# Moving half of the tokens' routing into the expert blocks of a one-core attention and mixture layer

## The chip, the core and the metric

The kernel runs on one core of a Trainium2 chip. It is written by hand, with one instruction stream for each engine: TensorE (PE), VectorE (DVE), ScalarE (ACT), GpSimd (POOL) and SyncE (SP), which only issues DMAs. Streams meet through counting semaphores. The metric is device time in microseconds (us) of one launch.

## The reference, cut to what matters

```python
mod = silu(c) @ wmod                        # sa, ca, ga, sb, cb, gb for each of 8 batches
h = layernorm(x) * (1 + ca) + sa
x = x + ga * attention(h)                   # 8 batches x 512 tokens x 512, 16 heads, causal
h = layernorm(x) * (1 + cb) + sb
logits = clip(h @ gate_w.T, -50, 50)        # 4096 tokens, 8 experts
top_w, top_idx = top_k(logits, 2); rw = softmax(top_w)
# each expert is the dense W plus 4096 scattered values of its own:
ffn = h @ W.T + sum over the 2 chosen experts of rw * (h @ scattered_e.T)
x = x + gb * ffn
```

The kernel folds the dense part into each expert's 512x512 matrix, so that a token's result is the weighted sum of two products with whole matrices.

## The kernel before, in words

A tile is 128 tokens; there are TILES = 32 of them, four for each batch. Two halves (HALVES) of TH = 16 tiles are routed apart.

1. **Attention**, batch by batch. In the pairs of batch b + 1 GpSimd modulates the second norm of batch b and stores it to `h_d` (`modulate`, `store_tokens`), also scattering the experts' values into `table_d` in DRAM. For the last batch there is no next one, so `residual`, `statistics_x`, `newton_x`, `normalise_x` and the modulation come after attention.
2. **Table stage** (lines 424 to 464, 676 to 692, 882 to 898, 1266 to 1290, 1752 to 1821). The table is read in 16 pieces, (k, n) with k and n from 0 to 3, into four buffers `tab[n]`. For each piece: SP loads it (L430), GpSimd (n even, L681) or VectorE (n odd, L1756) adds the dense matrix, ScalarE copies the rounded high part into `ew` (`high_weights`, L884), VectorE subtracts it for the low part (`low_weights`, L1761). Then the buffer takes piece (k + 1, n), which SP issues after a wait on that low part. In the same stage SP loads the 32 tiles of `h_d` (L436, two behind each table piece in SP's queue), TensorE turns each (`turn`, four fp32 transposes, L1273), ScalarE copies it out (`turned`, L892), TensorE computes the logits (`logits`, L1281), and VectorE picks the best two of eight for four tiles at a time (`best_two`, L1775 to L1781).
3. **Routing.** VectorE makes masks of the choices (L1827 to L1834), TensorE ranks them (L1294 to L1301), VectorE computes each token's place in its expert's list (L1836 to L1855). For each tile and choice (32 in a half), `hots` makes two one-hot matrices (L1862, L1863) and `index` multiplies them (L1307), which gives the row numbers (`rows_of`, L1869) of each block of 128 places.
4. **Expert blocks.** NBLK = 78 blocks, NB = 39 in a half. For block j, GpSimd gathers 128 rows of `h_d` by an indirect DMA (`pick`, L697), TensorE turns them (`turn_rows`, L1318), ScalarE and VectorE make the high and low parts (L907, L1885), TensorE does 12 matmuls with the expert's matrix (`expert`, L925 to L927), ScalarE copies the result out (`result_of`, L912), SP stores it (L482). TensorE issues `turn_rows(j + 1)` ahead of `expert(j)`. The second half's `hots` and `index` run in blocks 0 to 7, four a block.
5. **Combining.** From block 45 on for the first half, after the last block for the second: GpSimd fetches each token's two results (`fetch`, L702), VectorE weighs and adds them (`weigh`, `add_token`), SP stores the output.

Every stream is in order: an instruction that waits holds all behind it. `need(engine, name, n)` waits until n events of that name have happened.

## Time and profile before

| | us |
|---|---|
| median of 3 runs | 2028.98 (2025.32 to 2033.61) |
| profiled execution, its own time | 2031.82 |
| profiled execution, span | 2030.0 |
| TensorE busy | 1814.3 (89%) |
| VectorE busy | 1389.2 (68%) |
| GpSimd busy | 1018.0 (50%) |
| ScalarE busy | 976.3 (48%) |

The span runs from the first to the last instruction of the profiled execution. Its own time is 1.82 us more, and 2.84 us above the median of the runs. Two stages matter here: the one between the end of attention (about 1571 us) and the first matmul of expert block 0, and the expert blocks, which end near 1971 us.

### The profile page before, as it was taken

To read this page: it belongs to the slowest core of one execution; us is meant where nothing else is said; L and a number is where in the kernel's file an instruction comes from. 1 tells how busy PE (TensorE), PEld (TensorE's weight loads), DVE (VectorE), ACT (ScalarE), POOL (GpSimd) and SP (SyncE) were. 2 spreads that over 40 slices of the span, in tenths; PEclk is the share of its full clock that TensorE was granted. 3 is DMA by queue.
4 is the path that set the end of the run, shared out by engine and by line. 5 is a ranking of instruction groups with operands and counts; after the bars stand their busy time and mean duration, and the time that the engine had idled before them with its cause. 6 is when DMAs were issued, how large, how long until landed. Compare 5 with 4: busy or idle time off the path is not lost.

```text
span 2030.0 us, 27428 instructions
## 1 busy us (share of the span) xinstructions
PE 1814.3 (89%) x8914; PEld 1505.3 (74%) x8914; DVE 1389.2 (68%) x2529; ACT 976.3 (48%) x1623; POOL 1018.0 (50%) x1124
## 2 busy tenths in 40 slices
PE   6879999999899999989999998999999577999980
PEld 6567777878788777877878787877787576888860
DVE  2556666887787687778768777877776666423548
ACT  1136565555556465646655565555555441333320
POOL 0024543575567457556745764574556421224645
PEclk9889998999899899989989999999999555999995
DMA  6536432324222332322332233123224642456988
GB/s 186 186 122 200 150 113 72 109 64 160 73 84 94 109 97 81 134 90 85 102 110 84 89 114 115 63 94 119 84 73 141 198 153 67 153 166 206 326 286 311
DMA packets 130025, 267.20 MB, mean 132 GB/s; under 512 B 15448, under 2 KB 40664, under 8 KB 129752
## 3 DMA queue, kind: packets, MB, share of 16 engines
q1 hardware_dynamic: 107648, 205.02, 30.1%
q0 software_dynamic: 22240, 60.44, 9.9%
q8 instruction: 76, 1.25, 0.2%
q14 instruction: 61, 0.50, 0.1%
HBM read 198.63 MB, written 66.79 MB: 131 GB/s over the span
## 4 chain that ended last, share of the span: by engine, by line
PE 56%; DVE 22%; issue 7%; ACT 6%; POOL 5%; DMA 2%; PEldq 0%; SPq 0%; DVEq 0%; POOLq 0%; ACTq 0%
PE ps L925 14%; PE ps L927 13%; PE ps L926 13%; PE ps L1064 4%; DVE arena L1475 3%; DVE small L1469 3%; ACT arena L726 3%; PE ps L1098 2%; DVE turning L1445 2%; DVE work L1503 2%; ACT arena L770 2%; PE ps L1318 2%; PE ps L1281 2%; DVE h1r L1565 1%; DVE arena L1456 1%
## 5 line engine op out<-in xcount | busy, mean ns | idle before, releaser
L925 PE MATMUL ps<-arena 128*128 128x512 f32 (+1 forms) x1280 | 502.8, 393 | 53.7 <-DVE arena L1456 17.5
L926 PE MATMUL ps<-arena 128*128 128x512 f32 (+1 forms) x1280 | 481.3, 376 | 0.0
L927 PE MATMUL ps<-arena 128*128 128x512 f32 (+1 forms) x1280 | 480.7, 376 | 0.0
L562 POOL TENSOR_TENSOR arena<-small,arena 128x512 fp32r<-128x512 f32 x192 | 261.7, 1363 | 334.0 <-ACT small L772 334.0
L770 ACT ACTIVATE arena<-small 128x512 fp32r<-128x512 f32 x320 | 201.9, 631 | 441.9 <-DVE small L1469 439.8
L925 PEld LDWEIGHTS ps<-arena 128*128 128x128 f32 x1280 | 247.0, 193 | 123.7 <-issue 47.0
L1469 DVE SCALAR_TENSOR_TENSOR small<-ps,con 128x512 f32<-128x512 f32 x320 | 218.8, 684 | 88.2 <-PE ps L1064 88.0
L927 PEld LDWEIGHTS ps<-arena 128*128 128x128 f32 x1280 | 246.3, 192 | 43.9
L926 PEld LDWEIGHTS ps<-arena 128*128 128x128 f32 x1280 | 247.6, 193 | 39.7 <-issue 3.6
L726 ACT ACTIVATE arena<-ps 128x512 fp32r<-128x512 f32 x292 | 171.5, 590 | 182.5 <-PE ps L927 103.8
L1064 PE MATMUL ps<-arena 128*128 128x512 f32 (+1 forms) x768 | 213.9, 361 | 0.0
L772 ACT ACTIVATE small<-small 128x512 f32<-128x512 f32 x320 | 202.3, 632 | 10.2
L778 ACT ACTIVATE ps<-ps,ratio 128x512 f32<-128x512 f32 x256 | 163.0, 653 | 25.8 <-PE ps L927 14.7
L558 POOL TENSOR_TENSOR turning<-turning 128x512 f32<-128x512 f32 x64 | 99.9, 1560 | 133.9 <-DVE turning L1445 133.9
L1503 DVE SCALAR_TENSOR_TENSOR work<-ps,rl,work 128x512 f32<-128x512 f32 x224 | 161.5, 741 | 2.1 <-PE ps L927 2.0
L1456 DVE TENSOR_TENSOR arena<-ps,arena 128x512 fp32r<-128x512 f32 x128 | 88.2, 689 | 102.0 <-ACT arena L726 101.7
L697 POOL DMA_INDIRECT work<-h_d,small x78 | 73.8, 946 | 164.2 <-PE ps L1318 120.9
L1064 PEld LDWEIGHTS ps<-arena 128*128 128x128 f32 x768 | 139.8, 195 | 21.3
L1885 DVE TENSOR_TENSOR h1r<-ps,h1r 128x512 fp32r<-128x512 f32 x78 | 53.9, 691 | 133.6 <-ACT h1r L907 133.6
L1475 DVE TENSOR_TENSOR arena<-small,arena 128x512 fp32r<-128x512 f32 x128 | 144.4, 1128 | 0.0
L925 PE MATMUL ps<-arena,h1r 128*128 x312 | 129.8, 416 | 0.1
L912 ACT ACTIVATE small<-ps 128x512 f32<-128x512 f32 x78 | 46.6, 598 | 166.4 <-PE ps L927 166.4
(238 smaller groups left out, 3506.1 us busy)
## 6 DMA issues: line engine op xcount, KB each, us to landing
arena<-head_o SPq DMA_DIRECT2D x56, 1024.0 KB, 4.9
hw<-head_w SPq DMA_DIRECT2D x64, 512.0 KB, 3.6
pair_d<-small SPq DMA_DIRECT2D x78, 256.0 KB, 2.5
work<-in_x SPq DMA_DIRECT2D x8, 1024.0 KB, 6.2
head_o<-arena SPq DMA_DIRECT2D x8, 1024.0 KB, 4.3
table_d<-zeros SPq DMA_DIRECT2D x4, 2048.0 KB, 11.7
work<-in_x POOLq DMA_DIRECT2D x8, 1024.0 KB, 6.8
x_d<-work SPq DMA_DIRECT2D x8, 1024.0 KB, 6.9
```

The costliest lines, as they stand in the source:

```text
L562: pool.tensor_tensor(prob[:, g, 1, :], expo[:, g, :], prob[:, g, 0, :].bitcast(F32), ALU.subtract).then_inc(s["e_lo_pool"], 1)
L726: act.activation(dst, src, ACT.Copy).then_inc(s[done], 1)
L770: act.activation(prob[:, g, 0, :], clipped[:, g, :], ACT.Exp, scale=SCALE).then_inc(s["e_hi"], 1)
L772: act.activation(expo[:, g, :], clipped[:, g, :], ACT.Exp, scale=SCALE).then_inc(s["e32"], 1)
L778: act.activation(OP[t % 2], OP[t % 2], ACT.Copy, scale=ratio[:, u, t // 2, t % 2:t % 2 + 1]).then_inc(s["scaled"], 1)
L925: pe.matmul(o, wgt(0), act_(0), start=first, stop=False, skip_group_check=held)
L926: pe.matmul(o, wgt(1), act_(0), start=False, stop=False, skip_group_check=held)
L927: return pe.matmul(o, wgt(0), act_(1), start=False, stop=last, skip_group_check=held)
L1064: mm = pe.matmul(o, kr[:, k, keys], qs[:, u, 2, :, q0:q0 + n], start=False, stop=(k == 1))
L1469: V.scalar_tensor_tensor(out=clipped[:, g, :].rearrange("p (h n) -> p h n", n=n), in0=SB[(u + g) % 2].rearrange("p (h n) -> p h n", n=n), ...
L1475: V.tensor_tensor(prob[:, g, 1, :], expo[:, g, :], prob[:, g, 0, :].bitcast(F32), ALU.subtract).then_inc(s["e_lo"], 1)
L1503: V.scalar_tensor_tensor(out=acc[:, t, :], in0=OP[n % 2], scalar=by, in1=acc[:, t, :], op0=ALU.mult, op1=ALU.add).then_inc(s["o_add"], 1)
```

## The change

The first half's 16 tiles are turned, judged and ranked in the table stage as before, the second half's 16 inside the first half's expert blocks, one tile a block. In words:

- `h_d` becomes one tensor for each half. SP's table loop loads rows 4 to 15 only, one or two ahead of each table piece. Tiles 16 to 31 come through two buffers `brow`, issued by SP behind `store_result(j)`.
- In block j below 16, TensorE does `turn_b(j)` after `expert(j)`, ScalarE copies it (`turned_b`), and TensorE does the logits of the tile before; VectorE does `best_two` in blocks 5, 9, 13 and 17.
- `choose`, `starts`, `places` and `rows_and_experts` are the old routing steps for one half. For half 0 they run between low parts of k = 3. For half 1 they run at blocks 17, 19, 20 and 31; `ranks(1)` at block 18, its `hots` and `index` in blocks 22 to 29.
- The last batch's norm, modulation (all on VectorE now, four tiles in blocks 0 to 3) and store to `h_d` (GpSimd, behind `pick(7)`) go into the blocks. Its factors are loaded by GpSimd right after `residual`.
- The dense matrix is added to all 16 pieces by GpSimd. VectorE's `add_dense` is gone.
- The loads of `gb` and of the first three `x1` tiles move to block 18 in SP's queue. The routing tiles move from `work` to `con` and `small`.

```diff
-        h_d = nc.dram_tensor("h_d", [B * S, D], F32, kind="Internal").ap()
+        h_d = [nc.dram_tensor(f"h_d{a}", [TH * P, D], F32, kind="Internal").ap() for a in range(HALVES)]
...
-        RANK, TOTAL = ps[:, 2, 0:TILES * E], ps[:, 3, 0:HALVES * E]
-        IDX = [ps[:, 4 + n, 0:IW] for n in range(HALVES)]
+        RANK, TOTAL = [ps[:, 5 - n, 0:TH * E] for n in range(HALVES)], [ps[:, 5 - n, TH * E:(TH + 1) * E] for n in range(HALVES)]
+        IDX = [ps[:, 4, 0:IW] for n in range(HALVES)]
+        LGB, TURNB = [ps[:, 5 - n, 0:NT * E] for n in range(2)], ps[:, 7, :]
...
+            row = 4
             for k in range(1, KT):
                 for n in range(4):
+                    for t in range(row, min(TH, row + 1 + n % 2)):
+                        load_row(t)
...
                     need(sp, "ew_lo", (k - 1) * 4 + (n + 5))
                     table_piece(k, n)
-                    for t in range(2):
-                        load_row(4 + 2 * ((k - 1) * 4 + n) + t)
-            sp.wait_ge(s["h_out"], 16 * B)
-            for t in range((B - 1) * NT, TILES):
-                load_row(t)
...
+            def load_row_b(i):
+
+                if i == TH - NT:
+                    sp.wait_ge(s["h_out"], 16 * B)
+                if i >= 2:
+                    need(sp, "turn_b", i - 1)
+                sp.dma_start(brow[:, i % 2, :], h_tile[TH + i]).then_inc(row_slot[i % 2], 16)
...
-            sp.wait_ge(s["x1_out"], 16 * B)
             need(sp, "ew_lo", KT * 4 + 4)
-            load_gate(0)
-            load_gate(1)
-            need(sp, "lg_mm", TILES)
-            for t in range(3):
-                load_x1(t)
+            for i in range(2):
+                load_row_b(i)
             for j in range(NBLK):
                 store_result(j)
+                if j + 2 < TH:
+                    load_row_b(j + 2)
+                if j == TH + 2:
+                    need(sp, "hm_dve", NT)
+                    load_gate(0)
+                    load_gate(1)
+                    need(sp, "lg_mm", TILES)
+                    sp.wait_ge(s["x1_out"], 16 * B)
+                    for t in range(3):
+                        load_x1(t)
...
-                        store_tokens(b - 1, True)
+                        store_tokens(b - 1, not last)
...
+            pool.dma_start(lastrow[:, 0, :], gates_d[B - 1, 2 * D:3 * D].partition_broadcast(P)).then_inc(s["modrow_in"], 16)
+            pool.dma_start(lastrow[:, 1, :], gates_d[B - 1, 3 * D:4 * D].partition_broadcast(P)).then_inc(s["modrow_in"], 16)
+
             def dense(k):
-                for n in (0, 2):
+                for n in range(4):
                     pool.wait_ge(tab_slot[n], k * 16 + 16)
                     pool.tensor_tensor(tab[n], tab[n], dense_piece(k, n), ALU.add).then_inc(s["ew_f_pool"], 1)
...
             dense(1)
             newton_x(B - 1)
             dense(2)
-            modulate(B - 1, range(NT // 2))
-            need(pool, "hm", (B - 1) * 2 * NT + NT)
-            need(pool, "hm_dve", NT // 2)
-            pool.dma_start(h_t[B - 1], xres).then_inc(s["h_out"], 16)
             dense(3)
...
                 if j >= 4:
-                    need(pool, "turned", TILES + j - 3)
-                pool.indirect_dma_start(picked[j % 4], None, h_d, bass.IndirectOffsetOnAxis(ap=rows_of[:, j:j + 1], axis=0)).then_inc(pick_slot[j % 4], 16)
+                    need(pool, "turned", TH + j - 3)
+                pool.indirect_dma_start(picked[j % 4], None, h_d[j // NB], bass.IndirectOffsetOnAxis(ap=rows_of[:, j:j + 1], axis=0)).then_inc(pick_slot[j % 4], 16)
...
             need(pool, "idx", 1)
             for j in range(NB):
                 pick(j)
+                if j == 2 * NT - 1:
+                    need(pool, "hm_dve", NT)
+                    pool.dma_start(h_t[B - 1], xres).then_inc(s["h_out"], 16)
             need(pool, "idx", 2)
+            pool.wait_ge(s["h_out"], 16 * B)
             for j in range(NB, NBLK):
...
             def high_weights(k, n):
-                need(act, "ew_f" if n % 2 else "ew_f_pool", k * 2 + (n // 2 + 1))
+                need(act, "ew_f_pool", k * 4 + (n + 1))
                 act.activation(ew[:, 0, k, :, n * QD:(n + 1) * QD], tab[n].rearrange("p n e -> p e n"),
                                ACT.Copy).then_inc(s["ew_hi"], 1)
 
...
             for k in range(KT):
                 for n in range(4):
+                    piece = k * 4 + n
                     high_weights(k, n)
-                    for t in range(2):
-                        turned((k * 4 + n) * 2 + t)
-            need(act, "g_d", 1)
-            act.activation(thin[:, TILES:2 * TILES], thin[:, 0:TILES], ACT.Exp).then_inc(s["g_e"], 1)
+                    for t in range(min(TH, (3 * piece + 1) // 2), min(TH, (3 * piece + 4) // 2)):
+                        turned(t)
+
+            def turned_b(i):
+
+                need(act, "turn_b", i + 1)
+                need(act, "lg_mm", TH + i - 3)
+                act.activation(hT[:, i % 4, :, :], TURNB.rearrange("p (k n) -> p k n", k=KT), ACT.Copy).then_inc(s["hT_ev"], 1)
 
             def high_rows(j):
...
                     high_rows(j + 1)
                 result_of(j)
+                if j < TH:
+                    turned_b(j)
+                if j == TH + 4:
+                    need(act, "g_d", 1)
+                    act.activation(thin[:, TILES:2 * TILES], thin[:, 0:TILES], ACT.Exp).then_inc(s["g_e"], 1)
...
+            def turn_b(i):
+                pe.wait_ge(row_slot[i % 2], 16 * (TH // 4 + i // 2) + 16)
+                if i:
+                    need(pe, "hT_ev", TH + i)
+                for k in range(KT):
+                    mm = pe.transpose(TURNB[:, k * P:(k + 1) * P], brow[:, i % 2, k * P:(k + 1) * P], ident)
+                mm.then_inc(s["turn_b"], 1)
+
+            def ranks(a):
+
+                need(pe, "hots", a + 1)
+                flat = chosen16.rearrange("p t e -> p (t e)")
+                pe.matmul(RANK[a], later16, flat, start=True, stop=False)
+                for n in range(1, TH):
+                    mm = pe.matmul(RANK[a][:, n * E:TH * E], ones16, flat[:, 0:(TH - n) * E], start=False, stop=(n == TH - 1))
+                mm.then_inc(s["ranked"], 1)
+                need(pe, "totals", a + 1)
+                pe.matmul(TOTAL[a], ones, sums, start=True, stop=True).then_inc(s["ranked"], 1)
 
             done(pe, "rl", 2 * back + 1)
             for t in range(3):
                 turn(t)
-            for t in range(TILES):
-                if t + 3 < TILES:
+            for t in range(TH):
+                if t + 3 < TH:
                     turn(t + 3)
                 logits(t)
-
-            need(pe, "hots", 1)
-            flat = chosen16.rearrange("p t e -> p (t e)")
-            pe.matmul(RANK, later16, flat, start=True, stop=False)
-            for a in range(HALVES):
-                for n in range(1, TH):
-                    mm = pe.matmul(RANK[:, (a * TH + n) * E:(a + 1) * TH * E], ones16, flat[:, a * TH * E:((a + 1) * TH - n) * E],
-                                   start=False, stop=(a == HALVES - 1 and n == TH - 1))
-            mm.then_inc(s["ranked"], 1)
-            need(pe, "totals", HALVES)
-            pe.matmul(TOTAL, ones, sums, start=True, stop=True).then_inc(s["ranked"], 1)
+            ranks(0)
 
...
             for j in range(NBLK):
                 if j + 1 < NBLK:
                     turn_rows(j + 1)
+                if j == NB:
+                    need(pe, "exp_of", 2)
                 expert(j)
-                if j < TH // 2:
+                if j < TH:
+                    turn_b(j)
+                if 1 <= j <= TH:
+                    logits(TH + j - 1)
+                if j == TH + 2:
+                    ranks(1)
+                if TH + 6 <= j < TH + 6 + TH // 2:
                     for n in range(4):
-                        index(1, j * 4 + n)
+                        index(1, (j - TH - 6) * 4 + n)
...
-            dve.wait_ge(s["w_in"], 16)
-
-            def add_dense(k, n):
-                dve.wait_ge(tab_slot[n], k * 16 + 16)
-                V.tensor_tensor(tab[n], tab[n], dense_piece(k, n), ALU.add).then_inc(s["ew_f"], 1)
...
             def table_tile(k):
-                add_dense(k, 1)
-                low_weights(k, 0)
-                low_weights(k, 1)
-                add_dense(k, 3)
-                low_weights(k, 2)
-                low_weights(k, 3)
+                for n in range(4):
+                    low_weights(k, n)
...
+                raw = (LG if g < TH // NT else LGB)[g % 2]
...
             need(dve, "cur", 2 * ST)
-            best_two(0)
-            best_two(1)
-            table_tile(1)
-            best_two(2)
-            best_two(3)
-            table_tile(2)
-            for t in range(NT):
-            for t in range(NT // 2, NT):
-                link(V.tensor_tensor(xres[:, t, :], xres[:, t, :], modrow[:, 0, :], ALU.mult))
-                V.tensor_tensor(xres[:, t, :], xres[:, t, :], modrow[:, 1, :], ALU.add).then_inc(s["hm_dve"], 1)
-            best_two(4)
-            best_two(5)
-            need(dve, "hm", (B - 1) * 2 * NT + NT)
-            table_tile(3)
-            best_two(6)
-            best_two(7)
...
+            def choose(a):
+                need(dve, "top", 2 * TH * (a + 1))
+                link(V.tensor_copy(topf, topi[:, half_of[a], 0:2]))
+                V.tensor_tensor(first_hot, iota_t, topf[:, :, 0:1].broadcast_to(wide), ALU.is_equal)
+                link(V.tensor_tensor(second_hot, iota_t, topf[:, :, 1:2].broadcast_to(wide), ALU.is_equal))
+                V.tensor_tensor(chosen16, first_hot, second_hot, ALU.add).then_inc(s["hots"], 1)
+                need(dve, "hots", a + 1)
+                V.tensor_reduce(sums, chosen16.rearrange("p t e -> p e t"), AX.X, ALU.add).then_inc(s["totals"], 1)
+            def starts(a):
+                need(dve, "ranked", 2 * a + 2)
...
+            def places(a):
...
+                link(V.tensor_copy(place_low[:, :, half_of[a]], cut_i[:, :, TH:2 * TH]))
+            def rows_and_experts(a):
+                need(dve, "idx_mm", (a + 1) * 2 * TH)
+                V.tensor_scalar(rows_of[:, a * NB:(a + 1) * NB], IDX[a][:, 0:NB], -1.0, 0.0, ALU.add, ALU.max).then_inc(s["idx"], 1)
...
+                V.tensor_copy(blocks_of[:, a * NB:(a + 1) * NB], blocks_f).then_inc(s["exp_of"], 1)
+            def modulate_last(t):
                 normalise_x(B - 1, t)
+                if t == 0:
+                    dve.wait_ge(s["modrow_in"], 32 * B)
                 need(dve, "normx", (B - 1) * NT + t + 1)
+                link(V.tensor_tensor(xres[:, t, :], xres[:, t, :], lastrow[:, 0, :], ALU.mult))
+                V.tensor_tensor(xres[:, t, :], xres[:, t, :], lastrow[:, 1, :], ALU.add).then_inc(s["hm_dve"], 1)
...
+            best_two(0)
+            table_tile(1)
+            best_two(1)
+            best_two(2)
+            table_tile(2)
+            best_two(3)
+            choose(0)
+            low_weights(3, 0)
+            starts(0)
+            places(0)
+            low_weights(3, 1)
             for n in range(2 * TH):
                 hots(0, n)
+            rows_and_experts(0)
+            low_weights(3, 2)
+            low_weights(3, 3)
...
-            need(dve, "gates", 1)
             for j in range(NBLK):
                 low_rows(j)
-                if j < TH // 2:
+                if j < NT:
+                    modulate_last(j)
+                if NT < j <= TH + 1 and j % NT == 1:
+                    best_two(TH // NT + (j - NT) // NT)
+                if j == TH + 1:
+                    choose(1)
+                    V.tensor_tensor(thin[:, 0:TILES], topv[:, :, 1], topv[:, :, 0], ALU.subtract).then_inc(s["g_d"], 1)
+                if j == TH + 3:
+                    starts(1)
+                if j == TH + 4:
+                    places(1)
+                if TH + 6 <= j < TH + 6 + TH // 2:
                     for n in range(4):
-                        hots(1, j * 4 + n)
-                if j == TH // 2:
-                    need(dve, "idx_mm", 4 * TH)
-                    link(V.tensor_scalar(rows_f[:, 0:NB], IDX[1][:, 0:NB], -1.0, 0.0, ALU.add, ALU.max))
-                    V.tensor_scalar(rows_of[:, NB:NBLK], rows_f[:, 0:NB], float(TH * P), None, ALU.add).then_inc(s["idx"], 1)
+                        hots(1, (j - TH - 6) * 4 + n)
+                if j == TH + 7 + TH // 2:
+                    rows_and_experts(1)
+                if j == TH + 9 + TH // 2:
+                    need(dve, "g_e", 1)
+                    link(V.tensor_scalar(thin[:, 2 * TILES:3 * TILES], thin[:, TILES:2 * TILES], 1.0, None, ALU.add))
+                    link(V.reciprocal(gates2[:, 0, :], thin[:, 2 * TILES:3 * TILES]))
+                    V.tensor_tensor(gates2[:, 1, :], thin[:, TILES:2 * TILES], gates2[:, 0, :], ALU.mult).then_inc(s["gates"], 1)
+                    need(dve, "gates", 1)
                 n = j - NB - START
```

## Rows read from the trace of the kernel before

**Rows 1.** Busy time by stage: start:end, length, busy time by engine, TensorE's granted clock, DMA.
```profile
core 0: us, PE busy (x) PEld busy (x) DVE busy (x) ACT busy (x) POOL busy (x), PEclk, DMA share, GB/s
1579.00:1717.26 138.26, 94.29 (x441) 88.85 (x442) 92.19 (x255) 49.91 (x51) 32.10 (x35) 0.50 0.43 137
1717.26:1971.00 253.74, 252.95 (x1272) 210.26 (x1272) 105.49 (x207) 85.10 (x155) 105.35 (x105) 0.99 0.69 225
...
1620.00:1635.00 15.00, 15.00 (x75) 15.00 (x74) 3.86 (x14) 7.36 (x8) 3.38 (x2) 0.50 0.58 189
1721.00:1746.00 25.00, 25.00 (x140) 21.49 (x139) 16.23 (x63) 8.37 (x14) 6.58 (x7) 1.00 0.43 137
```

**Rows 2.** The chain that ended last, 1565 to 1718 us: start, length, engine and line.
```profile
1565.44 0.79 PE ps L1098 x8
...
1600.38 0.95 PE ps L1273 x4
1601.33 1.51 PE ps L1281 x8
...
1654.34 3.82 DVE work L1555 x4
...
1664.23 4.77 DMA h_d<-work
...
1717.26 0.79 PE ps L925
```

**Rows 3.** Timeline of GpSimd (POOL), table stage: start, length, line, idle and releaser before.
```profile
1597.86 1.96 POOL L681 TENSOR_TENSOR work<-work,small 128x1024 f32<-128x1024 f32 x1 [3.44 <-DMA work<-table_d]
1605.14 0.20 POOL L594 TENSOR_TENSOR nrx<-nrx 128x4 f32<-128x4 f32 x1 [5.32 <-DVE nrx L1439]
...
1611.21 0.20 POOL L597 TENSOR_TENSOR rstdx<-nrx 128x4 f32<-128x4 f32 x1 [0.18 <-POOL nrx L596]
...
1665.07 3.88 POOL L681 TENSOR_TENSOR work<-work,small 128x1024 f32<-128x1024 f32 x2
...
1711.03 1.17 POOL L697 DMA_INDIRECT work<-h_d,small  x1 [42.08 <-DVE small L1869]
```

**Rows 4.** Timeline of VectorE (DVE), table and routing stage.
```profile
1589.55 1.21 DVE L1756 TENSOR_TENSOR work<-work,small 128x1024 f32<-128x1024 f32 x1
1590.68 1.98 DVE L1761 TENSOR_TENSOR arena<-work,arena 128x1024 fp32r<-128x1024 f32 x1
1599.09 2.57 DVE L1761 TENSOR_TENSOR arena<-work,arena 128x1024 fp32r<-128x1024 f32 x1 [6.43 <-ACT arena L884]
...
1664.84 5.21 DVE L1756 TENSOR_TENSOR work<-work,small 128x1024 f32<-128x1024 f32 x1
...
1686.76 0.19 DVE L1775 TENSOR_SCALAR went<-ps 128x32 f32<-128x32 f32 x1 [5.46 <-PE ps L1281]
...
1696.96 0.29 DVE L1862 TENSOR_SCALAR hot<-con,small 128x128 fp32r<-128x128 f32 x1
```

**Rows 5.** Timeline of ScalarE (ACT), table stage.
```profile
1596.95 2.10 ACT L884 ACTIVATE arena<-work 128x1024 fp32r<-128x1024 f32 x1
```

**Rows 6.** DMA issues, 1560 to 1725 us: count, KB each, median us to landing.
```profile
work<-table_d SPq DMA_DIRECT2D x14, 512.0 KB, 5.0
h1r<-h_d SPq DMA_DIRECT2D x28, 256.0 KB, 4.6
```

**Rows 7.** Timeline of TensorE (PE) in the expert blocks.
```profile
1732.51 0.52 PE L1307 MATMUL ps<-hot 128*128 128x40 f32 x4
1732.87 0.65 PE L1318 MATMUL ps<-con,work 128*128 128x128 f32 x4
1733.28 0.48 PE L925 MATMUL ps<-arena,h1r 128*128 x1
...
1766.93 0.47 PE L925 MATMUL ps<-arena,h1r 128*128 x1
...
1770.12 0.47 PE L925 MATMUL ps<-arena,h1r 128*128 x1
```

More of the change, by code:

```diff
@@ L124, in build @@
         rawo = work[:, 0:3 * (L + D)].rearrange("p (u n) -> p u n", u=3)
+        brow = work[:, 2 * NT * D:2 * NT * D + 2 * D].rearrange("p (u n) -> p u n", u=2)
         small = sb("small", [P, PCOLS + 3 * S])
@@ new lines, in build @@
+        topf = lean[:, 0:2 * TH].rearrange("p (t a) -> p t a", a=2)
+        place_f = lean[:, 2 * TH:4 * TH]
+        cut_i = lean[:, 4 * TH:8 * TH].bitcast(U32).rearrange("p (a t) -> p a t", a=2)
+        blk_f, blk_start, blk_base, blk_end = (lean[:, 8 * TH + n * E:8 * TH + (n + 1) * E] for n in range(4))
+        blk_i = lean[:, 8 * TH + 4 * E:8 * TH + 6 * E].bitcast(I32).rearrange("p (a e) -> p a e", a=2)
+        assert PRO + NB * E + 8 * TH + 6 * E <= 2 * D and AREA + 3 * TILES <= PCOLS + 3 * S
@@ L263, in build @@
         x1_tile = x1_d.rearrange("(n p) d -> n p d", p=P)
-        h_t = h_d.rearrange("(b t p) d -> b p t d", t=NT, p=P)
-        h_tile = h_d.rearrange("(n p) d -> n p d", p=P)
+        h_t = [t for a in range(HALVES) for t in (h_d[a].rearrange("(b t p) d -> b p t d", t=NT, p=P)[n] for n in range(TH // NT))]
+        h_tile = [t for a in range(HALVES) for t in (h_d[a].rearrange("(n p) d -> n p d", p=P)[n] for n in range(TH))]
         pair_tile = [t for a in range(HALVES) for t in (pair_d[a].rearrange("(n p) d -> n p d", p=P)[j] for j in range(NB))]
@@ L1830, in _ @@
-            link(V.tensor_tensor(second_hot, iota_t, topf[:, :, 1:2].broadcast_to(wide), ALU.is_equal))
-            V.tensor_tensor(chosen16, first_hot, second_hot, ALU.add).then_inc(s["hots"], 1)
-            need(dve, "hots", 1)
-            for a in range(HALVES):
-                V.tensor_reduce(sums[:, a * E:(a + 1) * E], chosen16[:, a * TH:(a + 1) * TH, :].rearrange("p t e -> p e t"), AX.X, ALU.add).then_inc(s["totals"], 1)
-            need(dve, "ranked", 2)
-            link(V.tensor_scalar(blk_i[:, 0, :], TOTAL, float(P - 1), None, ALU.add))
@@ L1837, in _ @@
-            link(V.tensor_scalar(blk_i[:, 1, :], blk_i[:, 0, :], 7, None, ALU.logical_shift_right))
-            link(V.tensor_copy(blk_f, blk_i[:, 1, :]))
-            for a in range(HALVES):
-                link(V.tensor_tensor(cums[:, a * E:(a + 1) * E, :], below, blk_f[:, a * E:(a + 1) * E].rearrange("p (a e) -> p a e", a=1).broadcast_to([P, E, E]), ALU.mult))
-            link(V.tensor_reduce(blk_start, cums, AX.X, ALU.add))
-            link(V.tensor_scalar(blk_base, blk_start, float(P), None, ALU.mult))
@@ L1843, in _ @@
-            for a in range(HALVES):
-                n = slice(a * TH, (a + 1) * TH)
-                link(V.tensor_tensor(spot[:, n, :], RANK.rearrange("p (t e) -> p t e", e=E)[:, n, :],
-                                blk_base[:, a * E:(a + 1) * E].rearrange("p (t e) -> p t e", t=1).broadcast_to([P, TH, E]), ALU.add))
-            link(V.tensor_tensor(product[:, 0:TILES, :], spot, first_hot, ALU.mult))
-            link(V.tensor_tensor(product[:, TILES:2 * TILES, :], spot, second_hot, ALU.mult))
```

88 lines of the change are left out of this document (44 added, 44 removed).

## The prediction, made before the changed kernel was run

> **What bounds the kernel now.** I read the busy times by stage first, then the chain that ended last, then the timelines of each engine.
>
> The table stage, from the end of GpSimd's residual at 1579.0 to expert block 0 at 1717.26 [rows 1, 2], lasts 138.3 us, and no engine fills it: TensorE is busy for 94.3, VectorE for 92.2, ScalarE for 49.9, GpSimd for 32.1, at a granted clock of 0.50 (1.2 GHz) [rows 1]. The reader is to see a stage bound by order. The chain holds stretches of TensorE, one turn of 0.95 and one set of logits of 1.51 for each tile [rows 2], broken by waits: VectorE judges the logits of eight tiles before it takes the next table pieces, their low parts free the buffers, and SP loads rows only behind table pieces. Near 1654 the last batch's norm stands in the chain itself, then its 4.77 store to `h_d`, for which the last four row loads wait [rows 2].
>
> The expert blocks are TensorE's alone: 252.95 busy of 253.74 at clock 0.99 [rows 1]. A plain block takes 1770.12 - 1766.93 = 3.19 [rows 7]. The combine behind them starts from the last block's result, so it moves with it.
>
> So the change is worth what block 0 starts earlier, less what it adds to TensorE in the blocks.
>
> **The table stage after it, step by step.** I laid the new order of each queue out with the durations of the rows: dense add 1.96 on GpSimd [rows 3], high copy 2.1 [rows 5], low part 1.98 [rows 4], table load 5.0 and row load 4.6 from issue to landing [rows 6], turn 0.95, logits 1.51 [rows 2]. Laid out in the same way, the order of before puts the last `best_two` at 1687.1; the row has 1686.76 [rows 4]. That is my ground for trusting it to a few us.
>
> 1. *A dense add and a low part can't run together.* VectorE's dense add takes 1.21 alone [rows 4], and the one that began at 1664.84 took 5.21, with two adds of GpSimd, 3.88 together, starting at 1665.07 [rows 3]: 1.21 + 3.88 = 5.09. A low part is hit too: the one at 1599.09 took 2.57 instead of 1.98 [rows 4], with GpSimd adding until 1597.86 + 1.96 = 1599.82 [rows 3]. I treat the two kinds as one resource. The edit that gives all 16 adds to GpSimd is then not free: eight go from 1.21 to 1.96, 6.0 us more of it.
>    The Trainium skill ("SBUF — State Buffer", Who interferes with whom) says that a VectorE instruction with two SBUF inputs and a GpSimd instruction that reads SBUF exclude each other for their whole length; by that rule, which speaks against giving more adds to GpSimd, the trace agrees (5.21 for 1.21). By it block 0 starts where step 3 puts it; were the rule not to hold here, the same layout gives 1660 instead of 1666, 6 us earlier.
> 2. *Up to the first `hots`.* GpSimd issues two loads first (1.2 together, an estimate: one pick's issue takes 1.17 [rows 3]) and starts at 1580.2. Then come 16 adds x 1.96 = 31.4 and 14 low parts x 1.98 = 27.7, 59.1 in all. In the layout the resource is idle for a further 4.7, by the first high copy and by table landings around 1621 to 1623. Milestones: k = 0 done at 1598, k = 1 at 1613, k = 2 at 1631, last add 1642, low part (3, 1) at 1644.0. `newton_x`, 6.3 on GpSimd (1605.14 to 1611.41 [rows 3]), ends ahead of the landing of piece (2, 0). TensorE's 16 tiles at 2.46 end at 1629, ahead of `best_two(3)` at 1631; ScalarE's 16 x 2.1 and its copies of tiles lie beside all this. `choose`, `starts` and `places` lie between low parts and GpSimd's adds: before, from the last `best_two` to the first `hots` took 10.2 for both halves [rows 4]; I take 5.0 of VectorE and 1.3 of TensorE for one half, most of it beside GpSimd's last adds. Bounds: 1639.3 if the resource is never idle, 1649 if the routing steps cost their full 10.2 behind the last adds.
> 3. *To block 0.* From the first `hots` to the first pick's issue took 1711.03 - 1696.96 = 14.1 [rows 3, 4]; it is the same 32 tiles and choices, so the first pick goes at 1658. VectorE does the expert numbers (1.5, estimated) and two low parts (3.96) behind it, until 1663.3, later than the pick lands. Two turns of 0.95, a copy and a low part then give block 0 at 1666.3. Before, 6.2 passed from the pick to block 0 [rows 2, 3]; alone that would be 1664.2.
>
> Gain: 1717.3 - 1666.3 = 51.0. Between the bounds: 46 to 56.
>
> **What the blocks pay.** `turn_b` is four transposes as `turn_rows`, 1733.28 - 1732.87 = 0.41 [rows 7]. The logits are eight passes, four 128x128 fp32 weights against few columns; at full clock eight such passes took 0.79 (L1098) [rows 2], at half clock the logits themselves 1.51, half of which is 0.76. I take 1.20 and 0.05 for the change of operand: 16 x 1.25 = 20.0. `ranks(1)`, 16 small matmuls, at most 16 x 0.09 = 1.4 by the four `index` matmuls in 0.36 [rows 7]; I take 0.8. The 32 `index` matmuls of half 1 are only moved, from blocks 0 to 7 to 22 to 29. Sum 20.8; bounds 18 (all of it overlapped as in the nearest rows) and 27 (0.4 of bubble in each block).
>
> **What costs nothing, and its cover.** A block with a tile lasts 3.19 + 1.25 = 4.44.
> - The norm of the last batch: VectorE has 3.82 / 4 = 0.96 [rows 2] and two operations of 512 columns, below 1.21 each by the 1024-column add [rows 4], so at most 3.4 a tile, and some 0.7 of `low_rows`, in 4.44. `low_rows(j + 1)` is wanted a block later. Uncovered, it would cost 1 to 2 us in blocks 0 to 3.
> - `brow` loads: two buffers, issued after `turn_b(j)` and wanted two blocks (8.9) later, against 4.6 [rows 6]. Behind that wait in SP's queue stands `store_result(j + 1)`, itself a block later.
> - GpSimd waits for `hm_dve` behind `pick(7)`, and picks 8 and on are queued behind it. `modulate_last(3)` ends in block 3, pick 8 is wanted in block 7. The store, 4.77, is wanted by SP in block 10.
> - ScalarE: three copies of 512 columns a block, at most 3 x 1.05 by the 2.1 of 1024 [rows 5]. It waits for `turn_b(j)` behind `result_of(j)`; `high_rows(j + 2)` behind it is wanted only in the next block.
> - Block 17 is the tightest: `best_two(7)`, `choose(1)` and `low_rows(18)`, about 3.5, against 3.5 from the last logits to `expert(18)`. Zero to 1 us.
>
> **Sum.** -51.0 + 20.8 = -30.2 on a span of 2030.0: 1999.8. The execution's own time is 1.82 more, its median 2.84 below that: 2028.98 - 30.2 = 1998.8, say 1999.
>
> **Rivals.**
> - *Hand-offs in the blocks.* One bank for `turn_b`, and the tile goes TensorE, ScalarE, TensorE each block. If TensorE stood still for 1.3 more in each of 16 blocks, 21 us would go: 2020. Against it: each hand-off has a whole block, and blocks 0 to 7 of before carried `index` with its own hand-off to VectorE while TensorE was busy 25.00 of 25.00 [rows 1]. At 1.9 a block nothing is left.
> - *Slower: the clock.* In the table stage TensorE was busy 15.00 of 15.00 with turns and logits alone and the clock stayed at 0.50; with `index` between expert matmuls it stayed at 1.00 [rows 1]. If the inserted tiles took the clock down to 1.2 GHz through blocks 0 to 15, each block would take twice its time, 16 x 4.44 = 71 more: 2070. It becomes slower from the seventh such block on (7 x 4.44 = 31). Against it: 2.8 of 4.44 remain expert matmuls.
> - *More is gained.* If the routing steps and low parts pack better than in my layout (the shared resource never idle, 4.7 less; the pick path alone, 2 less), 1992.
> - *The change doesn't move block 0 by what it says*, since the table stage was bound by the loads of the table: with table and row loads 2 us longer the layout gives 1668.3, only 2 later. This is no case of its own.
>
> **How the numbers follow.** My forecast (gain 20 to 40) has 0.85, hand-off stalls 0.06, the clock 0.04, more gained 0.05. The range 1988 to 2014 takes in the bounds of both terms (-56 + 18 = -38, -46 + 27 = -19, hence 1991 to 2010) and part of each neighbour; it leaves the clock and the worst of the stalls out. About 0.5% (10 us) is what a measurement of this kernel tells from no change. Faster by more than that 0.91, within it 0.04 (stalls above 1.2 a block), slower 0.05 (the clock, or a wait in the blocks that I missed).
>
> **What would show it.** Right: the first expert matmul near 1666 (1660 to 1671); GpSimd's dense adds ending near 1642; L1555 gone from the stage and standing in blocks 0 to 3; blocks 0 to 15 at 4.4, 18 and on at 3.2, clock 1.00; the end of the last block 30 earlier and 59 from there to the end. Wrong: idle time of TensorE before `turn_b` (a row load is late) or before the first expert matmul of a block (`low_rows` is late), a granted clock under 1.00 in blocks 1 to 15, or dense adds that wait for table loads beyond k = 2.

## The result, and the profile after

The changed kernel takes 2000.14 us (median of 4, 1999.08 to 2001.98), the kernel before 2028.74 beside it (median of 4). The ratio is 0.9858, 95% interval 0.9837 to 0.988: 28.6 us less.

| us, profiled executions | before | after | difference |
|---|---|---|---|
| end of GpSimd's residual | 1579.03 | 1574.98 | -4.05 |
| from there to expert block 0 | 138.23 | 91.01 | -47.22 |
| block 0 to TensorE's last end | 252.96 | 274.14 | +21.18 |
| from there to the end of the span | 59.78 | 59.97 | +0.19 |
| span | 2030.0 | 2000.1 | -29.9 |

By stage, to be read against [rows 1] (the columns are the same):

```profile
core 0: us, PE busy (x) PEld busy (x) DVE busy (x) ACT busy (x) POOL busy (x), PEclk, DMA share, GB/s
1574.98:1665.99 91.01, 53.55 (x234) 48.65 (x235) 72.87 (x178) 41.32 (x34) 49.35 (x39) 0.50 0.45 144
1665.99:1940.13 274.14, 274.14 (x1482) 231.12 (x1482) 123.29 (x298) 94.35 (x171) 106.92 (x107) 1.00 0.70 231
```

TensorE lost 40.7 of its 94.29 busy us in the table stage. In the blocks it has no idle time at all, and the granted clock stays at 1.00. On TensorE's timeline, one block with a tile, from its first expert matmul at 1675.17 to that of the next block at 1679.65, and one without, from 1755.64 to 1758.82:

```profile
1673.54 0.60 PE L1324 MATMUL ps<-con,work 128*128 128x128 f32 x4
1673.97 0.96 PE L1316 MATMUL ps<-gate_sb,turning 128*128 128x8 f32 x8
1674.78 0.64 PE L1362 MATMUL ps<-con,work 128*128 128x128 f32 x4
1675.17 0.48 PE L959 MATMUL ps<-arena,h1r 128*128 x1
...
1679.65 0.48 PE L959 MATMUL ps<-arena,h1r 128*128 x1
...
1755.64 0.47 PE L959 MATMUL ps<-arena,h1r 128*128 x1
...
1758.82 0.47 PE L959 MATMUL ps<-arena,h1r 128*128 x1
```

`turn_b` takes 1673.97 - 1673.54 = 0.43 and the logits 0.81; the block lasts 4.48, one without a tile 3.18 ([rows 7]: 3.19). The norm of the last batch stands in the blocks, and TensorE, without idle time, doesn't wait for it (one line's instructions, with shortest, median and longest ns):

```profile
L1607 DVE TENSOR_SCALAR work<-work,mvx,rstdx x4: 537/537/542, 1665.8 to 1676.7; 128x512 f32<-128x512 f32 x4
```

GpSimd's timeline, against [rows 3]:

```profile
1547.20 0.88 POOL L638 DMA_DIRECT2D h_d<-work  x1 [0.31 <-POOL work L634]
1548.11 1.31 POOL L607 TENSOR_TENSOR turning<-turning,small 128x512 f32<-128x512 f32 x1
...
1573.39 1.59 POOL L564 TENSOR_TENSOR work<-work 128x512 f32<-128x512 f32 x1
...
1600.67 0.20 POOL L615 TENSOR_TENSOR nrx<-nrx 128x4 f32<-128x4 f32 x1
...
1602.11 1.81 POOL L618 TENSOR_TENSOR nrx<-nrx 128x4 f32<-128x4 f32 x1 [0.18 <-POOL nrx L617]
1604.11 1.78 POOL L615 TENSOR_TENSOR nrx<-nrx 128x4 f32<-128x4 f32 x1 [0.18 <-POOL nrx L618]
1606.06 3.64 POOL L616 TENSOR_TENSOR nrx<-nrx 128x4 f32<-128x4 f32 x1 [0.18 <-POOL nrx L615]
...
1613.33 0.20 POOL L618 TENSOR_TENSOR rstdx<-nrx 128x4 f32<-128x4 f32 x1 [0.18 <-POOL nrx L617]
1613.70 7.74 POOL L705 TENSOR_TENSOR work<-work,small 128x1024 f32<-128x1024 f32 x4 [0.18 <-POOL rstdx L618]
...
1635.49 1.97 POOL L705 TENSOR_TENSOR work<-work,small 128x1024 f32<-128x1024 f32 x1 [0.94 <-DMA work<-table_d]
1658.57 1.19 POOL L717 DMA_INDIRECT work<-h_d,small  x1 [21.11 <-DVE small L1890]
```

And the kernel before, from the same token store to the end of its residual:

```profile
1548.24 0.89 POOL L617 DMA_DIRECT2D h_d<-work  x1 [0.31 <-POOL work L613]
1549.12 0.60 POOL L600 DMA_DIRECT2D arena<-gates_d  x1
...
1577.44 1.59 POOL L543 TENSOR_TENSOR work<-work 128x512 f32<-128x512 f32 x1
```

VectorE's, against [rows 4]:

```profile
1596.04 1.26 DVE L1489 TENSOR_SCALAR nrx<-mvx 128x4 f32<-128x4 f32 x1
...
1598.80 1.99 DVE L1845 TENSOR_TENSOR small<-con 128x64 f32<-128x64 f32 x1
...
1601.88 7.81 DVE L1808 TENSOR_TENSOR arena<-work,arena 128x1024 fp32r<-128x1024 f32 x4
...
1644.51 0.28 DVE L1911 TENSOR_SCALAR hot<-con,small 128x128 fp32r<-128x128 f32 x1
```

And pieces of the chain that ended last (start, length, engine and line), against [rows 2]:

```profile
1604.32 4.57 DMA h1r<-h_d
...
1617.40 1.52 PE ps L1316 x8
...
1620.09 10.75 DVE arena L1808 x4
...
1632.69 2.00 DVE con L1857
...
1635.64 3.60 DVE arena L1808
...
1665.99 0.79 PE ps L959
```

Three things to see. `newton_x` (L615 to L618), which took 6.3 before [rows 3], now lasts from 1600.67 to 1613.53, because three of its operations on 128x4 elements took 1.81, 1.78 and 3.64 in place of 0.20, and the adds of k = 2 stand behind it. The chain itself does not run over `newton_x` there: from 1604.32 to 1618.92 it holds a row load and TensorE's turns and logits of four tiles, for which VectorE stood idle for 8.21 us ahead of `best_two(2)`; behind it the four low parts of k = 2 took 10.75, with adds beside them, against 7.84 in the experiment with `newton_x` moved. And from the token store of the last batch (L638) to the residual's end pass 1574.98 - 1547.20 = 27.8 us, in the kernel before 30.8, with `sum_last` (L607) now directly behind the store.

For the experiments a measure of noise: five profiled executions of kernels whose table stage is that of the changed kernel gave 91.01, 91.53, 90.23, 90.67 and 89.96 us for it, 90.7 on average. Below, "stage" is the stretch from the residual's end to block 0.

### The profile page after: what moved, and what is told of

Read it like the earlier page. It is cut to its first block, busy times and chain, and to the rows that moved or that the text cites. A ratio compares the mean times of both kernels' runs of the same rounds, so it can differ in the third digit from the quotient of the medians.

```text
span 2000.1 us, 27453 instructions
## 1 busy us (share of the span) xinstructions
PE 1789.5 (89%) x8917; PEld 1481.3 (74%) x8917; DVE 1385.0 (69%) x2544; ACT 977.8 (49%) x1623; POOL 1036.9 (52%) x1128
## 3 DMA queue, kind: packets, MB, share of 16 engines
q1 hardware_dynamic: 107648, 205.02, 30.8%
q8 instruction: 76, 1.25, 0.3%
## 4 chain that ended last, share of the span: by engine, by line
PE 56%; DVE 23%; issue 7%; ACT 6%; POOL 5%; DMA 2%; SPq 0%; PEldq 0%; DVEq 0%; POOLq 0%; ACTq 0%
PE ps L959 15%; PE ps L961 13%; PE ps L960 13%; PE ps L1098 4%; DVE arena L1527 3%; DVE small L1521 3%; ACT arena L750 3%; PE ps L1132 2%; DVE turning L1497 2%; DVE work L1555 2%; PE ps L1362 2%; ACT arena L794 2%; DVE arena L1808 1%; DVE h1r L1617 1%; DVE arena L1508 1%
## 5 line engine op out<-in xcount | busy, mean ns | idle before, releaser
L1098 PEld LDWEIGHTS ps<-arena 128*128 128x128 f32 x768 | 138.8, 193 | 21.2
```

The lines of the kernel that those rows point to most:

```text
L1098: mm = pe.matmul(o, kr[:, k, keys], qs[:, u, 2, :, q0:q0 + n], start=False, stop=(k == 1))
```

## Experiments

**The changed kernel again**, beside the runs of a later group, no edit.

> The changed kernel once more, beside new_order on the same chip. Every theory: 2000, stage 91.0, blocks 274.1; what differs is the noise of one execution's stage.

Median 2000.54 (4 runs), ratio 0.9855 [0.984, 0.9871]; stage 91.53, blocks 275.82, tail 59.59. The result repeats; the blocks vary by 1.7.

**`newton_x` behind the dense adds.**

```diff
             dense(1)
-            newton_x(B - 1)
             dense(2)
             dense(3)
+            newton_x(B - 1)
```

> The changed kernel with one move: newton_x, the 16 small GpSimd operations for the last batch's norm, goes behind the last dense add instead of between the adds of k = 1 and k = 2. In the changed kernel it took 12.9 us instead of 6.2, three of its operations standing behind low parts, and the add of piece (2, 0) started at its end, 1613.7. Theory A (the stage is bound by the dense adds and low parts excluding each other, in the order of the queues): the adds of k = 2 start some 4 us earlier and the stage from the end of GpSimd's residual to expert block 0 falls from 91.0 to about 87; time 4 us less, 1996. Rival (the stage is bound by the landings of the table loads and by TensorE's turns and logits, 2.46 a tile): the adds wait for data instead, the stage stays at 90 to 91 and the time at 2000.

Stage 88.24, 1.7 below the shortest of the five and 2.4 below their mean. Median 1999.19, ratio 0.9853 [0.9837, 0.9869], which can't be told from the changed kernel's. So the profile shows the term, and the time does not resolve it. This is one execution against five, and less than the 4 forecast: beside the last four adds three of VectorE's routing operations (L1857 to L1859) took 2.00, 1.98 and 1.95, where in the changed kernel only L1857 was stretched. Of the operations that are moved two are stretched in the new place too, where a low part runs, but now no add is behind them:

```profile
1634.00 1.70 POOL L617 TENSOR_SCALAR nrx<-nrx 128x4 f32<-128x4 f32 x1 [0.20 <-POOL nrx L616]
```

**Half of the dense adds back on VectorE.**

```diff
             def dense(k):
-                for n in range(4):
+                for n in (0, 2):
...
+            def add_dense(k, n):
+                dve.wait_ge(tab_slot[n], k * 16 + 16)
+                V.tensor_tensor(tab[n], tab[n], dense_piece(k, n), ALU.add).then_inc(s["ew_f"], 1)
...
             def table_tile(k):
-                for n in range(4):
-                    low_weights(k, n)
+                add_dense(k, 1)
+                low_weights(k, 0)
+                low_weights(k, 1)
+                add_dense(k, 3)
+                low_weights(k, 2)
+                low_weights(k, 3)
```

> The changed kernel with the dense adds of odd pieces back on VectorE, ahead of the low parts as they were, the rest of the change in place. Theory A (a dense add and a low part exclude each other whichever engine adds): 8 adds go from 1.96 to 1.21, 6.0 us less of the shared resource, but VectorE's queue now waits for the adds in order; laid out by hand the stage is 90 to 91 us against 91.0, the time within 2 us of 2000. Rival (GpSimd's adds run beside VectorE's low parts, which is what moving them would be good for): VectorE gets 8 x 1.21 = 9.7 us more, the stage is about 100 and the time 2009.

Stage 90.15, median 2002.14, ratio 0.9866 [0.985, 0.9883]: the same, as theory A had it. Which engine adds neither gains nor costs here. Its VectorE timeline shows the small operations at the lengths they have when GpSimd is not adding beside them, to be read against 1.26 and 1.99 above:

```profile
1590.91 0.17 DVE L1489 TENSOR_SCALAR nrx<-mvx 128x4 f32<-128x4 f32 x1
...
1592.58 0.22 DVE L1855 TENSOR_TENSOR small<-con 128x64 f32<-128x64 f32 x1
```

**The last batch's norm and store back in the table stage.**

```diff
             dense(3)
+            need(pool, "hm_dve", NT)
+            pool.dma_start(h_t[B - 1], xres).then_inc(s["h_out"], 16)
...
             table_tile(2)
+            for t in range(NT):
+                modulate_last(t)
             best_two(3)
...
-                if j < NT:
-                    modulate_last(j)
```

> The changed kernel with the last batch's norm, modulation (all on VectorE) and store back in the table stage, ahead of best_two(3); routing of the second half stays in the blocks. Theory A (the norm's worth is the VectorE time it takes there, since nobody waits for its store any more): four tiles at 0.54 + 0.69 + 0.69 = 1.9 each, with waits behind GpSimd's adds 8 to 12 us; stage 99 to 103, time 2008 to 2012. Rival (the norm was free in the table stage once the rows of the last batch are not loaded there): stage 91 to 93, time 2000 to 2002. Second rival (its whole old stretch of the chain returns, about 17 us): time 2017.

Stage 98.64, 7.9 above the mean of the five; median 2009.70, ratio 0.9905 [0.9888, 0.9921]. That is just below the 8 of theory A, and neither rival's 0 to 2 or 17. The norm now fills the chain from 1628.48 to 1641.01, 12.5 us, more than the 7.9 that it costs: its place in the chain is not its worth. The first tile's three operations are stretched beside GpSimd's last adds, to 2.07, 2.28 and 2.34:

```profile
1628.48 2.07 DVE work L1606
...
1635.28 0.47 DVE work L1606
```

**The kernel before, with its last four row loads free of the store.** Leaves out part of the computation: the last batch's tokens are judged by the rows of the first batch. The waits for the store are moved to the picks and to the routing.

```diff
-            sp.wait_ge(s["h_out"], 16 * B)
             for t in range((B - 1) * NT, TILES):
-                load_row(t)
+                load_row(t, t - (B - 1) * NT)
```

> The kernel before, with the last four row loads taken from batch 0's rows, so that they don't wait for the last batch's norm and store (the last batch's tokens are routed by other rows: that part of the computation is changed). GpSimd and VectorE wait for the store later, behind work that ends after it. The chain of before held the norm and the store for some 17 us. Theory A (a step's place in the chain is not its worth, since another chain is close behind): laid out by hand the stage falls by only 2.5 us, from 138.2 to about 136, since VectorE's two last dense adds of k = 3 still wait for the norm, and TensorE's last logits end at about the same time. Rival (the chain's stretch is its worth): stage 121, time 2012.

Stage 137.28 against 138.23 and a ratio of 1.0003 [0.9993, 1.0012]: nothing, where theory A had 2.5 and the rival 17. The 4.77 of the store's DMA [rows 2] is gone from the chain, but the norm stays in it, with what follows it: the store's issue, one of GpSimd's last adds, and ScalarE's copy of a tile.

```profile
1653.89 3.82 DVE work L1555 x4
...
1664.63 1.98 POOL work L680
...
1668.59 0.58 ACT turning L892
```

Together with the run above: the transfer that stood in the chain of the old kernel was worth about 1 at most, while the norm as a whole is worth 7.9 in the new one, where VectorE is busy for 72.87 of 91.01 even without it.

**Turns and logits of the 16 tiles twice in the table stage.**

```diff
-                for k in range(KT):
+                for k in list(range(KT)) * 2:
                     mm = pe.transpose(ps[:, t % 4, ...
...
-                logits(t)
+                logits(t, 2)
```

> The changed kernel with TensorE's turns and logits of the 16 tiles in the table stage each done twice, same result: 16 x 2.46 = 39.4 us more of TensorE there, as many as the 16 tiles that the change took out. Theory A (with 16 tiles TensorE's turns and logits, 39.4, lie just beside the adds and low parts, 59; with twice that they are the longer chain): laid out by hand the stage is 113.5 us against 91, that is 22 of the 39 are paid, block 0 later by 22 and the time about 2022. Rival (TensorE's work in the stage is hidden and only the order of the queues counts): stage within 3 us of 91. Second rival (it is all on the path): stage 130.

Stage 113.79, 23.1 above the mean; median 2023.93, ratio 0.9973 [0.9962, 0.9984]. From the landing of the first row load to the end of the last logits, 1587.67 to 1658.26, the chain is now TensorE alone (1.80 + 3.21 = 5.01 a tile, then the logits of the last four tiles in one piece):

```profile
1587.67 1.97 PE ps L1307 x8
1589.64 3.21 PE ps L1316 x16
1592.86 1.80 PE ps L1307 x8
...
1644.79 13.47 PE ps L1316 x64
```

So 16 tiles of TensorE put back (16 x (0.95 + 1.51) = 39.4 us of work) return 23 of the 47 us that the stage had gained. The other 24 are what is left: the norm (7.9 by the run above, taken alone), routing one half in place of two, and the order of the waits. The last two were not told apart, and nothing shows that the parts add up.

**Turns and logits in the blocks twice; three times; turns three and logits five times.**

```diff
-                for k in range(KT):
+                for k in list(range(KT)) * 2:
                     mm = pe.transpose(TURNB[:, ...
...
-                    logits(TH + j - 1)
+                    logits(TH + j - 1, 2)
```

> The changed kernel with the inserted work of TensorE doubled in blocks 0 to 16: turn_b does its four transposes twice and the logits their four matmuls twice, with the same result. Theory A (the blocks are TensorE's alone, and what is inserted adds its own length): 16 x (0.43 + 0.81) = 19.8 us more, block 4.48 to 5.7, clock 1.00, time 2020. Rival (the inserted work partly fills gaps): less than 10 us more. Second rival (the share of narrow work takes the granted clock down to 0.5): over 60 us more.

> The changed kernel with the inserted tile's transposes and logits three times in blocks 0 to 16, same result, between tile_twice (granted clock 1.00 in every stretch of blocks) and narrow_most (0.76 to 0.84). [...]

> The changed kernel with the inserted tile's transposes three times and its logits five times in blocks 0 to 16, same result: 16 x (3 x 0.43 + 5 x 0.81) = 85 us of narrow work beside 16 x 2.8 of expert matmuls. Theory A (expert matmuls once a block keep the granted clock at 1.00): blocks of 8.5, 16 x (2 x 0.43 + 4 x 0.81) = 66 us more than the changed kernel, 2066. Rival (the share of narrow work takes the clock to 0.5 as in the table stage): clock near 0.5 in blocks 0 to 16, over 130 us more than the changed kernel, 2130 or later.

| | added, 16 blocks, at full clock | blocks | more than after | median |
|---|---|---|---|---|
| twice | 19.8 | 295.93 | 21.8 | 2021.36, ratio 0.9962 [0.9948, 0.9976] |
| three times | 39.7 | 321.68 | 47.5 | 2047.58 (one run) |
| 3 turns, 5 logits | 65.6 | 377.62 | 103.5 | 2104.43 (one run) |

The added column is 16 x the repeats of 0.43 and 0.81. The first line is what the work itself costs (20.1 more than the second execution of the changed kernel, 275.82). In the others something else is paid, and the granted clock shows it (windows of the three kernels in turn, columns as above; 1.00 is 2.4 GHz, 0.50 is 1.2, and a number between is the mean of a stretch with both, as the last two rows show for 2 us each):

```profile
1675.00:1700.00 25.00, 25.00 (x179) 22.75 (x177) 6.27 (x21) 8.38 (x14) 4.62 (x5) 1.00 0.57 178
```

```profile
1675.00:1700.00 25.00, 25.00 (x176) 22.98 (x176) 3.92 (x6) 5.46 (x10) 3.69 (x4) 0.93 0.48 153
```

```profile
1675.00:1700.00 25.00, 25.00 (x160) 23.00 (x159) 3.43 (x6) 4.45 (x8) 2.74 (x3) 0.80 0.37 118
...
1720.00:1722.00 2.00, 2.00 (x20) 2.00 (x19) 0.00 (x0) 0.26 (x1) 0.00 (x0) 1.00 0.62 222
...
1724.00:1726.00 2.00, 2.00 (x9) 1.81 (x9) 0.13 (x1) 0.60 (x1) 0.52 (x1) 0.50 0.00 0
```

TensorE is busy 25.00 of 25.00 in each. In attention, from 1200 to 1570, the clock is 0.98 in all three, so that the lower numbers belong to the blocks, although two of the kernels have one run each. The run with 3 turns and 5 logits fits neither of its forecasts: 2104.43 against 2066 (clock 1.00) and 2130 or later (0.5). The rival that called for a lower clock names a real mechanism: it was not seen with twice what this change inserts, and was seen with three times.

**The kernel before, with the last batch's two factor loads issued late.** VectorE's modulation is given a wait for them.

```diff
                     if p == 6 and not first:
-                        store_tokens(b - 1, True)
+                        store_tokens(b - 1, not last)
...
             residual(B - 1, range(NT // 2))
+            load_modrow(B - 1)
```

> The kernel from before with one move: the two loads of the norm's scale and shift rows for the last batch are issued on GpSimd behind the last batch's residual adds, not in the middle of that batch's attention. Nothing leaves the table stage or the blocks. Theory (the two issues of 0.6 us stand in GpSimd's queue ahead of its sum of exponentials, and attention's last pairs follow that queue): from the token store that precedes them to the residual's end the trace falls from 30.8 us to about 27.7, the table stage grows by at most the 1.2 of the two issues, and the time comes out 2 to 3 us below the kernel before. Rival (the three microseconds of the changed kernel come from another part of the change, the layout or the tokens' two tensors): 30.8 stays, and the time is the same or up to 1.2 above.

```profile
1546.18 0.89 POOL L617 DMA_DIRECT2D h_d<-work  x1 [0.31 <-POOL work L613]
1547.09 1.31 POOL L586 TENSOR_TENSOR turning<-turning,small 128x512 f32<-128x512 f32 x1
...
1573.90 0.59 POOL L600 DMA_DIRECT2D arena<-gates_d  x1
```

From the store to the residual's end: 1573.96 - 1546.18 = 27.8. In the kernel before the same stretch is 30.8 (1548.24 to 1579.03), with the two loads at 1549.12 and 1549.67, 0.60 each, between the store and `sum_last`; it is 31.0 in the run with free row loads, and 27.7 to 27.8 in all ten executions with the change. The stage is 138.57, 0.3 longer. Median 2027.31 (11 runs) against 2030.10 (15 runs), ratio 0.9985 [0.9976, 0.9994]. This edit alone is worth some 3 us in the kernel before, by the interval 1.2 to 4.9. The delay grows on the way: counted from the store, `sum_last` starts at 0.91 in place of 1.98, the next such sum (L586 again) at 12.44 in place of 13.98, and the residual, behind a wait for VectorE, at 21.00 in place of 24.02.

**Another order of the table stage**: statistics and constants ahead of the first table tile, `newton_x` last, low part (2, 0) ahead of `best_two(2)`, and `turn_rows` of blocks 0 and 1 ahead of the wait for the last low parts.

```diff
+            for t in range(NT):
+                statistics_x(B - 1, t)
+            deviation_x(B - 1)
+            table_tile(0)
             need(dve, "cur", 2 * ST)
...
             best_two(1)
+            low_weights(2, 0)
             best_two(2)
```

> The changed kernel with the table stage put in another order, same work: statistics_x, deviation_x and VectorE's constants ahead of the first low part (VectorE stood idle there for 6.3 us), newton_x behind the last dense add, best_two(2) behind the low part of piece (2, 0), and TensorE's turn_rows(0) and (1) ahead of the wait for the last low part. Theory A (order of the queues and the exclusion of adds and low parts set the stage): laid out by hand 82.7 us against 91.0, time about 1992, 8 us less than the changed kernel run beside it. Rival (the stage is at its bound by data, as newton_late's 2.8 of the 4 us hint): 87 to 88, time 1997.

Stage 86.36, 4.3 below the mean of the five. Median 1997.29 (5 runs), ratio 0.9838 [0.9825, 0.9852]; the changed kernel beside it 2000.54. It is the fastest version measured, though the intervals overlap. The layout by hand had 82.7 and 1992; the rival, a bound by data, had 87 to 88 and 1997, and came closer. The chain of this run holds a row load and then TensorE's turns and logits of ten tiles, from 1593.63 to 1618.34:

```profile
1589.35 4.24 DMA h1r<-h_d
...
1616.82 1.52 PE ps L1316 x8
```

So with the order of the adds mended, the rows and TensorE are what is left in that stretch. Its first constants now meet three adds of GpSimd issued back to back (VectorE's row, then GpSimd's):

```profile
1576.14 6.77 DVE L1836 TENSOR_SCALAR small<-con,small 128x16 f32<-128x16 f32 x2
...
1576.92 5.81 POOL L705 TENSOR_TENSOR work<-work,small 128x1024 f32<-128x1024 f32 x3
```

Two operations on 16 columns, 0.37 together elsewhere, took 6.77: they ended at 1582.91, the third add at 1582.73. They had begun 0.78 ahead of the first add, while GpSimd issued its two loads; what held them in that stretch isn't shown.

## Why the prediction was right, point by point

- **The table stage, 87.3 laid out.** 91.0 measured, 90.7 on average. The laid-out order held: low parts of k = 1 end at 1609.7 (laid out 1613, which is 1609 once the 4 us earlier residual is taken off), the last add at 1637.46 (1642, so 1638), first `hots` to first pick 1658.57 - 1644.51 = 14.1 as before. The loss lies between: low parts of k = 2 end at 1630.84 where 1627 was due. From the first pick (1658.57) to block 0 it took 7.4 where 8.3 was laid out; 4.6 late at low part (3, 1), by the next point but one, less 0.9 here is the 3.7 between 91.0 and 87.3.
- **The term that was mis-sized: `newton_x`, "6.3 on GpSimd", ahead of the landing of piece (2, 0), at no cost.** It took 12.9. I had treated dense adds and low parts as one resource and left the small operations out of it. Moving it returned 2.4 of the stage against the mean of the five, 2.8 against the profile shown. On VectorE the same holds: L1489, L1845 and L1857 took 1.26, 1.99 and 2.00 where 0.17, 0.22 and some 0.3 are their lengths. The first two stand ahead of the low parts of k = 1, which ended on time all the same.
- **The exclusion of adds and low parts** held: four low parts of k = 1 without an add beside them took 7.81, 1.95 each; four of k = 2, with the last of k = 2's adds and some of k = 3's beside them, 10.75. The first term of the sum, 59.1 + 4.7 of idle, gave the last low part (3, 1) at 1644.0, which ended at 1644.6, but with 4 us of head start: 4.6 late.
- **TensorE's 16 tiles, taken as something beside the sum,** ended near 1626.5 (laid out 1629, so 1625), but four of them and a row load stand in the chain ahead of `best_two(2)`. Adds and low parts alone do not bound the stage, and the new order, with the adds better placed, gained 4.3 of the 8.3 laid out.
- **A step left out: the two issues had an old place too.** I charged the two factor loads with 1.2 in the table stage and gave nothing for their leaving the last batch's attention, where they stood in front of `sum_last`. That is the 3.1 by which the residual ends earlier; the late-load experiment on the kernel before shows it alone. It hid the error above: 47.2 + 4.05 = 51.3, against 51.0 forecast. The total was right partly because two misses cancelled. The last 1 us of the 4.05 is where the store stood, which moves by more than that from execution to execution.
- **The blocks, 20.8.** 21.2 measured; a tile 1.24 by its rows (1.25) and 4.48 a block (4.44). `ranks(1)`: from 1748.07 to 1748.87, 0.8.
- **Costs put at nothing in the blocks** were nothing: TensorE busy 274.14 of 274.14, so no hand-off, row load, norm or block 17 held it up. The hand-off rival (2020) falls by that row.
- **The clock rival (2070)** was rightly low: 1.00 with the change, and with twice its work.
- **More gained (1992)** would have needed the shared resource never idle. The new order came 4.3 of the way in the profile, with TensorE then in the chain.
- **The page cited.** The Trainium skill ("SBUF — State Buffer", Who interferes with whom) has VectorE and GpSimd exclude each other for the whole length of an instruction. The rows agree (low parts of 3.60 and 10.75 for four), and they agree down to 128x4 operations, where I did not apply it: the stretched operations, begun at 1602.11, 1604.11 and 1606.06, end at 1603.92, 1605.89 and 1609.70, where, at 1.95 each from 1601.88 on, the first, the second and the fourth of the low parts of k = 1 end.

## What to carry to other kernels

When two engines exclude each other, lay out every instruction of the pair, small ones too: of a chain of sixteen 0.2 us operations three met the other's 2 us instructions, and it took 12.9 in place of 6.3. Cost a moved step at both ends, what it delays in the new place and what it stops delaying in the old; two issues of 0.6 us in front of the sum that attention follows delayed its end by 3.0, and behind the residual the stage grew by 0.3. And work may be put between the matmuls of a full TensorE at its own price, if a run with twice as much of it still shows the clock at 1.00.

## What the runs showed of the hardware that was not expected

- Tiny GpSimd operations, 0.20 alone, took 1.70 to 3.64 beside low parts of VectorE, and tiny VectorE operations 1.26 to 2.00 for 0.17 to 0.3 beside GpSimd's adds. Not all are hit: in the changed kernel the four statistics of the norm (L1590) took 2.44 beside an add, 2.45 before, and the four MAX8 of `best_two(3)` 0.37 as elsewhere.
- Whether the other engine gets its turn between instructions issued back to back differs. VectorE waited for two adds (5.21 [rows 4]) and for three (6.77), but with `newton_x` behind the adds it came in after one each time (2.00, 1.98, 1.95), and GpSimd waited for one low part twice and then for two (1.81, 1.78, 3.64). What decides it was not tried.
- TensorE, busy 25.00 of 25.00 each time, was granted 1.00, 0.93 and 0.80 in the three kernels with more turns and logits in a block; in the last the addition cost 103.5 in place of 65.6. Having no idle time does not keep the clock at 2.4 GHz: in the table stage of the kernel before it was 0.50 with 15.00 of 15.00 busy [rows 1].
- Two issues that take 1.1 of GpSimd's queue (1549.12 to 1550.22) delayed the end of attention by 3.0. The trace has 1.1, then 1.5, then 3.0 of delay, the last behind a wait for VectorE; why it grows was not tried.
